# Cross attention on eight cores: row maxima of two heads in one two-bank reduction, scores and maxima sharing three double buffers

**Profiler page.** One profiled execution on the slowest core, in us unless ns is written; L12 is line 12 of the kernel. 1 busy time (PEld: TensorE's weight loads), 2 busy tenths in 40 slices (PEclk: granted clock), 3 DMA queues, 4 the chain that ended last, 5 costly groups with the idle time before them and its releaser, 6 DMA issues. The chain is left out here.

```text
span 374.8 us, 9395 instructions; the slowest of 8 cores (370.1 to 374.8 us)
## 1 busy us (share of the span) xinstructions
PE 316.7 (84%) x3018; PEld 150.7 (40%) x3018; DVE 234.7 (63%) x581; ACT 216.7 (58%) x358; POOL 79.4 (21%) x150
## 2 busy tenths in 40 slices
PE   6577997769999989999999899999996767676874
PEld 2226666424543333333334333334343433343442
DVE  0353856557779878898987897995327394144231
ACT  1066435155228777878785677877972644632554
POOL 4028118135200003000011160240001020122000
PEclk9778999699999999999999999999999889998598
DMA  6997322210212220000000000000000000000000
GB/s 140 293 302 256 92 80 109 103 67 0 80 69 109 106 83 1 2 3 2 3 2 2 2 3 2 2 3 0 3 2 2 1 2 1 2 0 3 0 3 28
DMA packets 6671, 18.35 MB, mean 49 GB/s; under 512 B 912, under 2 KB 2912, under 8 KB 6624
## 3 DMA queue, kind: packets, MB, share of 16 engines
q1 hardware_dynamic: 6128, 17.59, 14.3%
q10 hardware_dynamic: 496, 0.16, 0.2%
HBM read 15.84 MB, written 1.90 MB: 47 GB/s over the span
## 5 line engine op out<-in xcount | busy, mean ns | idle before, releaser
L1102 DVE TENSOR_REDUCE mpart<-ring 128x1 f32<-128x401 f32 x256 | 134.7, 570 | 25.0 <-PE ring L895 23.1
L1060 ACT ACTIVATE pT<-sT 128x1024 f32<-128x1024 f32 (+1 forms) x104 | 104.7, 1023 | 19.3 <-PE sT L911 17.7
L895 PE MATMUL ring<-Kst,Qu 64*128 64x401 f16 x256 | 76.0, 336 | 4.8 <-DVE mpart L1102 3.2
L926 PE MATMUL acc<-pT,v 128*9 128x256 f32 (+1 forms) x832 | 64.2, 381 | 0.1
L895 PEld LDWEIGHTS ring<-Kst,Qu 64*128 64x128 bf16 x256 | 22.6, 93 | 61.1 <-issue 55.6
L911 PE MATMUL sT<-Qs,Kst 64*128 64x256 bf16 (+1 forms) x416 | 46.3, 272 | 0.1
L911 PEld LDWEIGHTS sT<-Qs,Kst 64*128 64x128 f16 (+1 forms) x416 | 17.5, 95 | 12.6 <-issue 9.1
L926 PEld LDWEIGHTS acc<-pT,v 128*9 128x9 f32 (+1 forms) x832 | 12.5, 88 | 22.8 <-issue 22.5
L1695 DVE TENSOR_REDUCE c_nmax<-lring 128x2 f32<-128x256 f32 (+1 forms) x32 | 15.6, 550 | 9.3 <-PE lring L1404 9.3
L1394 PE MATMUL lring<-l_masks,identb 128*128 128x256 bf16 x64 | 11.3, 306 | 10.3 <-DVE c_nmax L1695 6.6
L1155 POOL TENSOR_TENSOR accS<-accS,rinv 128x256 f32<-128x256 f32 x8 | 5.8, 726 | 66.1 <-ACT rinv L1044 66.1
(11 more groups left out here) (342 smaller groups left out, 476.5 us busy)
## 6 DMA issues: line engine op xcount, KB each, us to landing
Kst<-kscr SPq DMA_DIRECT2D x32, 200.1 KB
xnat<-in_x_rows_dram SPq DMA_DIRECT2D x4, 512.0 KB, 13.6
xcols<-in_x_cols_dram SPq DMA_DIRECT2D x4, 512.0 KB, 16.3
ctxT<-in_ctx_cols_dram SPq DMA_DIRECT2D x2, 800.5 KB, 10.9
kscr<-khl SPq DMA_DIRECT2D x4, 400.2 KB
wt<-in_weights_dram SPq DMA_DIRECT2D x1, 576.0 KB, 16.7
cm<-in_const_mats_dram SPq DMA_DIRECT2D x1, 512.0 KB, 15.8
wp<-in_wp_dram SPq DMA_DIRECT2D x2, 256.0 KB, 9.4
```

The source lines that it names most:

```text
L895: mm(bank("UNIT", n)[:, 0:UCOL], Qu[b][64 * o:64 * o + 64, 2 * q + i, P * half:P * half + P], keys.Kst[b][64 * o:64 * o + 64, 2 * q + i, 4 ...
L926: ins = mm(acc[32 * i:32 * i + HD + 1, 0:L], keys.v9[b][0:r, kt, 4 * q + i, :], pT[s % PBUF][0:r, i % 2, L * (i // 2):L * (i // 2) + L], s ...
L1060: activation(pT[s % PBUF][0:r, :, :], sT[s % 2][0:r, :, :], ACT.Exp).then_inc(exp_done, 1)
L1102: v.tensor_reduce(mpart[gr % 2][:, half, 2 * i + o, c:c + 1], bank("UNIT", n)[:, 0:UCOL], AX.X, ALU.max)\
```

**Old kernel.**

| what | value |
|---|---|
| time, median of 3 runs | 377.61 us (376.95 to 379.96) |
| span of the profiled execution, slowest core | 374.8 us (cores: 370.1 to 374.8) |
| mean granted TensorE clock of that core | 0.946 |
| PE busy | 316.7 us, 84% |
| VectorE (DVE) busy | 234.7 us, 63% |
| ScalarE (ACT) busy | 216.7 us, 58% |
| maxima on VectorE, first to last start | 82.1 to 252.2 us |
| exponentials on ScalarE, first to last start | 110.5 to 276.0 us |

**Computes.**

```python
def _L0_xattn_ref(x_query, x_context, Wq, Wkv, Wp, bp, ln_g, ln_b):
    # H, D = 16, 8; SCALE = sqrt(8)
    q = (x_query @ Wq).reshape(B, Nq, H, D).transpose(0, 2, 1, 3)
    kv = (x_context @ Wkv).reshape(B, Nc, 2, H, D)
    k = kv[:, :, 0].transpose(0, 2, 1, 3)
    v = kv[:, :, 1].transpose(0, 2, 1, 3)
    q = layernorm(q, ln_g, ln_b)
    k = layernorm(k, ln_g, ln_b)
    q = q * SCALE
    attn = jax.nn.softmax(jnp.einsum('bhqd,bhkd->bhqk', q, k), axis=-1)
    out = jnp.einsum('bhqk,bhkd->bhqd', attn, v)
    return out.transpose(0, 2, 1, 3).reshape(B, Nq, H * D) @ Wp + bp

# x = x + _L0_xattn_ref(_layernorm(x), ctx_1024, ...)
```

**Modification.**

- The two heads of a pair of units (the same queries and tokens, rows 0 to 63 and 64 to 127 of the stacked keys) are now written by two adjacent matmuls into the two banks of one double buffer, and one VectorE instruction takes both maxima. There are 16 pairs for a group in place of 32 units.
- PSUM is laid out anew. Three double buffers (`slots`) go round between scores and pairs, in the order of the program; in the fill (before step 16) and from step 104 on only two of them do, and the third serves small items. Between these, all small items have one bank, `spare`. `acc` stays.
- `PATTERN` sets for each of a group's 13 steps the order of scores (S), pairs (P), values (V) and side items (X).
- The stacks of queries of the second row move from steps 39, 41, 43, 45 to 46, 59, 61, 63; the denominators and the output product stand two steps later; ScalarE copies a group's result after the exponential of the step and no longer before it, and those stacks one step later.
- In the fill, 4 (or 2) dummy products follow each pair, where 2 (or 1) followed each unit, with one more from step 9 on in both.

```diff
-UNITS = 32
+PAIRS = 16
-RING = 3
+PATTERN = ("SPVX", "SPPVX", "SPVX", "SVX", "PSVPX", "SPVPX", "SPVX", "SVX", "PSPVX", "SPPVX", "SPVX", "SVXP", "SPVX")
+COPY = 2
+SHIFT_AT, DEN_AT, OUT_AT = 1, 3, 5
+STACKS = (46, 59, 61, 63)
...
+def pair_parts(n):
+    group, u = divmod(n, PAIRS)
+    return group, u // 8, u // 4 % 2, u % 4
...
+def behind(kind, n, step):
+    return kind in ('STACK',) and KT + LAG < step < TAIL
...
-        add(3 * KT + 2 * q, "STACK", 4 + q)
+        add(STACKS[q], "STACK", 4 + q)
     for gr in range(GROUPS):
-        add(KT * (gr + 1) + 1, "SHIFT", gr)
-        add(after_scores(gr, 3), "DEN", gr)
+        add(KT * (gr + 1) + SHIFT_AT, "SHIFT", gr)
+        add(after_scores(gr, DEN_AT), "DEN", gr)
         if gr % 4 == 3:
-            add(after_scores(gr, 5), "OUT", gr // 4)
+            add(after_scores(gr, OUT_AT), "OUT", gr // 4)
...
-        sT = [ps(f"sT{n}", [P, 2, KCH]) for n in range(2)]
-        ring = [ps(f"ring{n}", [P, KCH]) for n in range(RING)]
-        acc = ps("acc", [P, KCH])
+        slots = [ps(f"slot{n}", [P, 2, KCH]) for n in range(3)]
+        spare, acc = ps("spare", [P, KCH]), ps("acc", [P, KCH])
...
         def order(step):
-            units = [("UNIT", u) for u in units_of(step)]
+            pairs = [("PAIR", n) for n in pairs_of(step)]
             s, v = score_step(step), score_step(step - VLAG)
-            scores = [("SCORES", s)] if s >= 0 else []
-            values = [("VALUES", v)] if v >= 0 else []
-            return scores + units[0:1] + values + units[1:2] + side.get(step, []) + units[2:]
+            out = []
+            for x in PATTERN[step % KT]:
+                if x == "P" and pairs:
+                    out.append(pairs.pop(0))
+                elif x == "S" and s >= 0:
+                    out.append(("SCORES", s))
+                elif x == "V" and v >= 0:
+                    out.append(("VALUES", v))
+                elif x == "X":
+                    out += side.get(step, [])
+            return out
...
+        def banks_of_program():
+            where, before, last, turn = {}, {}, {}, {}
+            for step in range(first, last_step):
+                for kind, n in order(step):
+                    if kind == "VALUES" or kind in WITHOUT_PE:
+                        continue
+                    wide = kind in ("PAIR", "SCORES")
+                    fill = step < KT + LAG or step >= TAIL
+                    if wide:
+                        choices, use = ((0, 1), "wide") if fill else ((0, 1, 2), "wide")
+                    elif fill:
+                        choices, use = (4, 5, 6), "small"
+                    else:
+                        choices, use = (6,), "small"
+                    k = turn[use] = turn.get(use, -1) + 1
+                    b = choices[k % len(choices)]
+                    mine = (2 * b, 2 * b + 1) if wide else (b,)
+                    where[kind, n] = b
+                    before[kind, n] = list(dict.fromkeys(last[m] for m in mine if m in last))
+                    for m in mine:
+                        last[m] = kind, n
+            return where, before
...
                 def bank_free(kind, n):
-                    banks, use, i = place[kind, n]
-                    if i >= len(banks):
-                        before, m = use[i - len(banks)]
-                        pe.wait_ge(freed[before], count(before, m))
+                    for x, m in before[kind, n]:
+                        pe.wait_ge(freed[x], count(x, m))
...
-                    mm(bank("UNIT", n)[:, 0:UCOL], Qu[b][64 * o:64 * o + 64, 2 * q + i, P * half:P * half + P],
-                       keys.Kst[b][64 * o:64 * o + 64, 2 * q + i, 400 * c:400 * c + UCOL],
-                       start=True, stop=True).then_inc(unit_mm, 1)
+                    for o in range(2):
+                        ins = mm(slot("PAIR", n)[:, o, 0:UCOL], Qu[b][64 * o:64 * o + 64, 2 * q + i, P * half:P * half + P],
+                                 keys.Kst[b][64 * o:64 * o + 64, 2 * q + i, 400 * c:400 * c + UCOL], start=True, stop=True)
+                    ins.then_inc(pair_mm, 1)
...
-                    need(pe, exp_done, s - 1)
...
-                            if kind == "UNIT" and step < WARM:
-                                for k in range((1 if step in side else 2) + (step >= 9)):
-                                    keep_warm()
+                            elif kind == "PAIR":
+                                pair(n)
+                                if step < WARM:
+                                    for k in range((2 if step in side else 4) + (step >= 9)):
+                                        keep_warm()
...
-                        v.tensor_reduce(mpart[gr % 2][:, half, 2 * i + o, c:c + 1], bank("UNIT", n)[:, 0:UCOL], AX.X, ALU.max)\
-                         .then_inc(unit_max, 1)
+                        v.tensor_reduce(mpart[gr % 2][:, half, 2 * i:2 * i + 2, c], slot("PAIR", n)[:, :, 0:UCOL], AX.X, ALU.max)\
+                         .then_inc(pair_max, 1)
```

More of the change, by code:

```diff
@@ L706, with pairs_of @@
 GROUPS = 4 * B
-UNITS = 32
+PAIRS = 16
 UCOL = 401
 LAG = 3
-RING = 3
 WARM = KT + LAG + 1
 VLAG = 2
+PATTERN = ("SPVX", "SPPVX", "SPVX", "SVX", "PSVPX", "SPVPX", "SPVX", "SVX", "PSPVX", "SPPVX", "SPVX", "SVXP", "SPVX")
+COPY = 2
+SHIFT_AT, DEN_AT, OUT_AT = 1, 3, 5
+STACKS = (46, 59, 61, 63)
 PBUF = VLAG + 1
-def units_of(step):
+def pairs_of(step):
     group, j = divmod(step, KT)
-    return range(UNITS * group + UNITS * j // KT, UNITS * group + UNITS * (j + 1) // KT) if 0 <= step < KT * GROUPS else range(0)
+    before = lambda k: sum(x.count("P") for x in PATTERN[0:k])
+    return range(PAIRS * group + before(j), PAIRS * group + before(j + 1)) if 0 <= step < KT * GROUPS else range(0)
+def pair_parts(n):
+    group, u = divmod(n, PAIRS)
+    return group, u // 8, u // 4 % 2, u % 4
 def score_step(step):
@@ L801, in stage_cross @@
         xsq, qsq, root, qa, qres = *late.sq, *late.nrs, late.ytok
-        sT = [ps(f"sT{n}", [P, 2, KCH]) for n in range(2)]
-        ring = [ps(f"ring{n}", [P, KCH]) for n in range(RING)]
-        acc = ps("acc", [P, KCH])
-        unit_mm, unit_max, neg_max, max_split, score_mm, exp_done, pv_mm, acc_out, ready = (sem(n) for n in (
-            "unit_mm", "unit_max", "neg_max", "max_split", "score_mm", "exp_done", "pv_mm", "acc_out", "ready"))
+        slots = [ps(f"slot{n}", [P, 2, KCH]) for n in range(3)]
+        spare, acc = ps("spare", [P, KCH]), ps("acc", [P, KCH])
+        pair_mm, pair_max, neg_max, max_split, score_mm, exp_done, pv_mm, acc_out, ready = (sem(n) for n in (
+            "pair_mm", "pair_max", "neg_max", "max_split", "score_mm", "exp_done", "pv_mm", "acc_out", "ready"))
         shift_mm, shifted, den_mm, rinv_ln, rinv_in, out_norm, out_mm = (sem(n) for n in (
@@ L818, in stage_cross @@
         rows = lambda kt: P if kt < KT - 1 else LAST
-        freed = {"UNIT": unit_max, "SHIFT": shifted, "DEN": rinv_ln, "OUT": x_added, "KEY": keys.ksq_in, "VAR": keys.krs_ln,
-                 "VAL": keys.v9_in, "CENTRE": xsq_in, "QMM": qc_in, "QVAR": q_ln, "QNAT": q_res, "STACK": stack_in, **late.freed}
+        freed = {"PAIR": pair_max, "SCORES": exp_done, "SHIFT": shifted, "DEN": rinv_ln, "OUT": x_added, "KEY": keys.ksq_in,
+                 "VAR": keys.krs_ln, "VAL": keys.v9_in, "CENTRE": xsq_in, "QMM": qc_in, "QVAR": q_ln, "QNAT": q_res,
+                 "STACK": stack_in, **late.freed}
@@ L825, in stage_cross @@
         count = lambda kind, n: late.at[kind, n] if kind in late.freed else n + 1
         def order(step):
-            units = [("UNIT", u) for u in units_of(step)]
+            pairs = [("PAIR", n) for n in pairs_of(step)]
             s, v = score_step(step), score_step(step - VLAG)
-            scores = [("SCORES", s)] if s >= 0 else []
-            values = [("VALUES", v)] if v >= 0 else []
-            return scores + units[0:1] + values + units[1:2] + side.get(step, []) + units[2:]
-        spare = [sT[n][:, o, :] for n in range(2) for o in range(2)]
@@ L843, in bank @@
+        last_step = last
+        where, before = banks_of_program()
+        slot = lambda kind, n: slots[where[kind, n]]
         def bank(kind, n):
-            banks, use, i = place[kind, n]
-            return banks[i % len(banks)]
+            b = where[kind, n]
+            return spare if b == 6 else slots[b // 2][:, b % 2, :]
         def query_parts(n):
@@ L883, in keep_warm, with pair @@
                        skip_group_check=True)
-                def unit(n):
-                    gr, u = divmod(n, UNITS)
+                def pair(n):
+                    gr, i, half, c = pair_parts(n)
                     b, q = divmod(gr, 4)
-                    i, half, c, o = u // 16, u // 8 % 2, u // 2 % 4, u % 2
-                    if u == 0:
+                    if n % PAIRS == 0:
                         if b == 0:
@@ L904, in scores @@
                         pe.wait_ge(shifted, gr + 1)
-                    if s == 0:
```

(52 more changed lines are left out.)

**Estimate beforehand.** The prediction took VectorE to set the pace in smooth stretches of the cross attention, waiting for TensorE in rough ones. It summed 377.6 - 9 (VectorE starts) + 3 (sharing) to about 371.5 us, range 361 to 382.

**Outcome.** Faster: a run takes 2.8% less time than it did.

The changed kernel took 367.17 us, median of 4 runs (366.68 to 368.87). The ratio to the kernel before is 0.972, with a 95% interval of 0.967 to 0.977: 2.8% faster, some 10 us. Some executions of every kernel here run a few per cent longer on part of the cores, and the ratios leave them out.

A forecast was written before the change was run, and what follows sets the result against it.

The forecast's parts named there:

- VectorE sets the pace; 128 starts less give back 9 us: Cross attention: a pair's maxima need 0.92 us, not 1.00; 10 us less on VectorE, about 9 given back beside scores.
- Adjacent matmuls may also overlap on TensorE: Cross attention: adjacent matmuls on separate halves of the rows may overlap on TensorE; no size given.
- Sharing three double buffers and one small bank costs 3 us: Cross attention: 29 uses per group share three double buffers, small items queue for one bank; 3 us lost for both.
- Nothing for the fill: First group's maxima, beside which no scores run: no gain or loss counted.

The follow-up runs named there:

- the plain order: Changed kernel with every step in the order of the kernel before (scores, first pair, values, second pair, side items): 0.984 of the kernel before (0.978 to 0.989).

**Why the time came out near the forecast, and for another reason.**

**The main cause.** The change gains through TensorE: the two 401-column matmuls of a pair lie on opposite halves of the rows and run at the same time, 0.34 us for both where the same work on one half takes 0.51, and they have a whole double buffer to do it in. Call the first group's maxima, beside which no scores run yet, the fill, and the stretch from the end of the first group's maxima to the end of the eighth's groups 2 to 8. In the changed kernel, with the pair's two heads put on one half of the rows and the rest kept, groups 2 to 8 took 150.4 us in place of 141.0 and the fill 19.7 in place of 18.2: 10.9 us, and the kernel took 1.003 (0.995 to 1.011) of the time before: the gain was gone. The buffers are part of it. In the kernel before, with its units issued in adjacent twos but with the ring of three banks, the overlap was the same (44.4 us of TensorE's time for 256 matmuls, not 76.0), yet the kernel took 394.8 us, 5% more than before, with TensorE waiting 28.2 us for the banks.

The Trainium skill, "TensorEngine Tiling (Array Packing)", section "Key Properties", says that different tiles can load weights and multiply in parallel, and that changing the tiling mode drains the engine. The trace agrees with the first in the 0.34 against 0.51 us; with the second in the fill, where two units and two dummy products of 128 rows (matmuls whose result is not used) took 0.98 us alternating, and 0.77 grouped two and two on one half of the rows.

**"VectorE sets the pace; 128 starts less give back 9 us": the step that failed.** The saving itself was a little smaller than taken. Nine single maxima that took 4.49 us end to end have starts 0.49 us apart, and five paired ones 0.92, so a pair saves 0.06 us and not 0.08, 7.7 us in all. The five, in the changed kernel, where one takes 0.99:

```profile
148.61 4.68 DVE L1151 TENSOR_REDUCE mpart<-slot 128x2 f32<-128x802 f32 x5 [1.03 <-PE slot L937]
```

The Trainium skill, "Vector Engine (DVE) Microarchitecture Reference", section "Measured stream behaviour on trn2", has about 75 ns of fixed cost for each built-in one- or two-source instruction; about 60 were measured here, for a maximum. But putting two maxima back for each pair cost only 2.7 us in groups 2 to 8 and 0.4 in the fill. The forecast read the pace from nine maxima end to end, a smooth stretch of 4.5 us, and so gave a group of 32 maxima 16 us; a group took 21.0 (147.1 over seven). Across the whole stretch VectorE waited for TensorE, and the rows showed it: over 130 to 270 us

```profile
DVE mpart L1102 <- PE ring L895: 13.8, 39, 1.0
...
PE ring L895 <- DVE mpart L1102: 2.9, 6, 0.8
```

VectorE was kept waiting 13.8 us by TensorE, TensorE 2.9 us by VectorE. The engine with the small wait was the one to speed up.

**"Adjacent matmuls may also overlap on TensorE":** right, but it stood in the forecast without a price, and it was the largest term. A bound could be had from the kernel before, where the 256 matmuls filled 76.0 us of TensorE's modelled time at 0.34 us each: if each two took the 0.34 us of one, 128 twos would fill 43 us and free about 33 (an estimate). They filled 43.4. Of the freed time the kernel got back 10.9 us by the run with both heads on one half.

**"Sharing three double buffers and one small bank costs 3 us":** right in kind. With the pairs on one half of the rows and two maxima for each, all else as changed, groups 2 to 8 took 152.6 us, 5.5 more than in the kernel before. That is not the price of sharing alone, and no run isolates it. The kernel before had some overlap by chance that this one lacks (its 256 matmuls of 0.34 us filled 76.0 us, not 86), which makes 5.5 too much; the hand-made order (1 us) and 14 dummy products fewer, 9 of them behind the fill at 0.11 us of TensorE each, make it too little. The waits at buffers show in the changed kernel; TensorE, 125 to 265 us:

```profile
PE slot L937 <- ACT pT L1105: 3.7, 12, 0.6
PE slot L949 <- DVE mpart L1151: 2.4, 8, 0.5
PE slot L937 <- DVE mpart L1151: 1.5, 6, 0.3
PE spare L1011 <- ACT l_nrs L1061: 1.1, 1, 1.1
PE spare L1482 <- ACT Qs L1072: 1.0, 1, 1.0
PE spare L1468 <- ACT Qs L1072: 0.9, 1, 0.9
```

Pairs wait for the exponential and scores for the maxima, 6.1 us, and the single small bank stops TensorE three times for about 1 us, the size forecast. The hand-made order of scores, pairs and values takes off about 1 us: with the order of the kernel before put back, groups 2 to 8 took 142.2 us in place of 141.0.

Groups 2 to 8 thus add up: 147.1 before, plus 5.5 for all the rest of the change, less 8.9 for overlap (152.6 on one half to 143.7 on two, both with two maxima for a pair), less 2.7 for the paired maxima, 141.0.

**"Nothing for the fill":** wrong, 5.3 us. TensorE was never idle there (10.00 of 10 us busy from 90 to 100 us), filled by dummy products, and a unit with one dummy took 0.49 us, as much as VectorE's maximum. Pairs with two dummies take 0.60. With overlap and the paired maxima both undone the fill still took 20.0 us and not 23.5, so 3.5 of the 5.3 us come from the rest. The timeline offers two parts: the grouping (0.21 us for each two units, 16 times 0.21 is 3.4), and five dummy products fewer between the first and the last matmul of the fill, 39 and not 44, at 0.11 us each (0.6). That they make up the 3.5 is argued; no run takes them apart. And they pay only with buffers of two banks: with overlap, grouping and fewer dummies in the ring of three banks the fill took 22.6 us, TensorE busy 17.5 of them and waiting for maxima and a copy in the rest.

**The end of the kernel was left out of the sum, and took 2.9 us more in the profiled execution.** Behind the last exponential both kernels issue the same instructions, but five of the eight cores took 98.7 to 98.9 us before, and all took 101.7 to 102.0 after. The clock is the difference. Behind the same 8 dummy products and 1.87 us of idle time it fell in the changed kernel to its lower level; stretches of 5 us, with the granted clock third from the end (1.00 is 2.4 GHz, 0.50 is 1.2 GHz), changed kernel:

```profile
273.00:278.00 5.00, 3.07 (x24) 1.48 (x24) 4.56 (x20) 0.78 (x3) 1.02 (x4) 1.00 0.00 0
278.00:283.00 5.00, 4.07 (x19) 1.97 (x17) 1.80 (x9) 2.31 (x6) 0.00 (x0) 0.50 0.01 2
283.00:288.00 5.00, 4.14 (x20) 2.13 (x18) 1.69 (x4) 3.57 (x8) 0.00 (x0) 0.82 0.00 0
```

kernel before, the same distance behind its last exponential:

```profile
286.00:291.00 5.00, 3.02 (x20) 1.26 (x16) 4.70 (x20) 1.04 (x3) 1.02 (x4) 1.00 0.01 3
291.00:296.00 5.00, 3.62 (x16) 1.99 (x17) 1.48 (x7) 2.01 (x5) 0.00 (x0) 0.71 0.00 2
296.00:301.00 5.00, 3.25 (x19) 1.64 (x17) 2.62 (x6) 3.56 (x8) 0.00 (x0) 0.95 0.00 0
```

Two cores of the kernel before had the low clock there too and took the same 102.0 us, and with the plain order, which left this part as it is, five of eight cores took 98.7 to 98.9 again. So the loss goes with when the clock falls, not with an instruction that was added. What sets that moment stays open, and so does whether the change moved it: the same code took either length on different cores.

**The sum.** The forecast had 9 us gained on VectorE in groups 2 to 8, 3 lost to sharing, and 6 in all. Measured on the slowest cores were 6.3 us in groups 2 to 8 and 5.3 in the fill, less 2.9 at the end. The net term of groups 2 to 8 came out right with its parts exchanged: the engine named gave 2.7 us, and the one left unpriced about 9. That 371.5 us lies near the 367.2 measured is luck more than a reading of the mechanism.

**What to carry to other kernels.**

Two matmuls of 64 rows on opposite halves, issued back to back into different banks, cost TensorE here what one costs, 0.34 us; give such twos buffers of two banks, several of them, before pairing them, since in a ring of three single banks the pairing alone lost 5%. When several engines are nearly full, ask which of them keeps the others waiting over the whole stretch (13.8 against 2.9 us here), not which one runs end to end in its smoothest few microseconds. Price every overlap that a change makes possible, and look at filler work too: dummy products put between short matmuls kept TensorE busy for the whole 23.5 us of the fill, and VectorE waiting.

**What was not expected of the hardware.**

Alternating matmuls of 64 and of 128 rows has a price of its own: two 401-column matmuls and two 256-column dummies took 0.98 us in turns and 0.77 us two and two, at the full clock and without any overlap within the two. And the tail of this kernel, from the last exponential on, came in two lengths, 98.7 to 100.1 and 101.2 to 102.9 us over the 64 cores of all these profiled runs. The granted clock separates them: over the first 45 us of the tail its mean was 0.85 to 0.92 on the 23 cores of the short length and 0.78 to 0.83 on the 41 of the long one. A single fall does not: two cores with 99.3 and 99.4 us were at 0.50 about 15 us behind the last exponential, as most of the long ones were.
